# Attention groups in two parts of five chunks instead of five parts of two

## The diff under test

A group of G = 10 chunks is divided into PARTS = 2 parts of W = 5 chunks; it was divided into five parts of two. Each cast and each exponential covers 625 elements of a partition instead of 250, and the semaphores `left_ready`, `right_ready`, `used` and `powered` are one per part, so they hand over five chunks at a time. The buffers are as large as before. The constants are used in this phase alone.

```diff
@@ -23,7 +23,7 @@
 HALF = NB // 5
 G = 2 * HALF
 RING = 4
-PARTS = 5
+PARTS = 2
 W = G // PARTS
 S = 128
 
```

## What the kernel has to compute

```python
h = x @ Wn.T + bn
e = edge_attr @ We.T + be
xj = h[src].reshape(-1, H, C)
ee = e.reshape(-1, H, C)
a = jax.nn.leaky_relu(jnp.sum((xj + ee) * attn, axis=-1), NEG_SLOPE)
m = jax.ops.segment_max(a, dst, num_segments=N)
a = jnp.exp(a - m[dst])
denom = jax.ops.segment_sum(a, dst, num_segments=N)
a = a / (denom[dst] + 1e-16)
msg = (xj * a[..., None]).reshape(-1, H * C)
out = jax.ops.segment_sum(msg, dst, num_segments=N)
return jax.nn.relu(out)
```

## Baseline

| | |
|---|---|
| median of 3 runs | 4171.52 us (4168.4 to 4174.19) |
| profiled execution, its own time | 4176.29 us |
| its span | 4174.2 us |
| busy PE / DVE / ACT, share of the span | 78% / 61% / 41% |
| `att_power` (L2094, DVE) | 1190 instructions, 319.9 us, 343 ns each |
| exponential (L2041, ACT), 250 elements | 595 instructions, 242.8 us, 408 ns each |
| cast of `att_left` (L2038, ACT), 250 elements | 595 instructions, median 384 ns |
| `att_ps` products of chunks (L2020, PE) | 2380 passes, 312.9 us |
| `att_ps` products with the features (L1992, PE) | 1250 passes, 277.4 us |
| stretch of the attention sums | 2526 to 3184 us |

### One profiled run, no edit

How to read it: one execution, slowest core, us unless ns; L and a number is a source line. 1 busy time by engine, 2 the same in 40 slices (tenths; PEclk the granted TensorE clock), 3 DMA queues, 4 the chain that set the end, 5 groups by cost and what they waited for, 6 DMA issues and landing times. The chain is left out here.

```text
span 4174.2 us, 85095 instructions
## 1 busy us (share of the span) xinstructions
PE 3259.2 (78%) x18482; PEld 2414.6 (58%) x18483; DVE 2527.8 (61%) x7454; ACT 1719.2 (41%) x5557; POOL 1135.3 (27%) x908
## 2 busy tenths in 40 slices
PE   5555556988888867999743336899997799998988
PEld 4333335887787765767532225778886344544455
DVE  7999998988876753244588887777665200000454
ACT  1555553344445542011398866777763000000111
POOL 1788888888888300101000000000000000000002
PEclk9999999999999988999855558999999899999989
DMA  2444443667879864757665544433331443542047
GB/s 101 112 114 112 111 111 83 177 208 232 248 240 284 296 233 130 210 170 210 175 206 185 179 129 151 139 123 122 107 94 43 150 150 106 199 153 77 1 175 263
DMA packets 437986, 658.36 MB, mean 158 GB/s; under 512 B 98732, under 2 KB 294167, under 8 KB 437762
## 3 DMA queue, kind: packets, MB, share of 16 engines
q1 hardware_dynamic: 354306, 526.63, 40.4%
q10 hardware_dynamic: 53040, 121.95, 8.0%
q0 software_dynamic: 30544, 8.56, 2.8%
HBM read 440.04 MB, written 216.02 MB: 157 GB/s over the span
## 5 line engine op out<-in xcount | busy, mean ns | idle before, releaser
L1015 POOL DMA_INDIRECT slots<-all_B,put_index x800 | 1043.7, 1305 | 342.9 <-issue 238.1
L1897 POOL MEMSET c_T<- 128x28 f32 x1 | 0.1, 148 | 1971.9 <-POOLq L141 1971.9
L2445 DVE TENSOR_TENSOR upd_pre<-upd_po,upd_bias 125x512 f32<-125x512 f32 x25 | 17.3, 692 | 619.7 <-PE upd_po L2376 619.7
L1261 ACT ACTIVATE lm_raised<-lm_hot,srt_words 128x125 f32<-128x125 bf16 x1200 | 356.2, 385 | 78.6 <-DVE lm_top L1176 64.0
L989 PE MATMUL put_ps<-put_right_in,put_left_in 128*128 128x125 f32 x2380 | 334.4, 289 | 61.0 <-ACT put_left_in L848 60.3
L1296 PE MATMUL lm_ps<-lm_v,lm_node 125*128 x1220 | 170.1, 184 | 262.4 <-DVEq L1163 93.7
L2020 PE MATMUL att_ps<-att_right,att_left 128*125 128x125 f32 x2380 | 312.9, 285 | 67.7 <-ACT att_right L2041 54.6
L989 PEld LDWEIGHTS put_ps<-put_right_in,put_left_in 128*128 128x128 f32 x2380 | 294.4, 197 | 87.7 <-ACT put_left_in L848 72.6
L2020 PEld LDWEIGHTS att_ps<-att_right,att_left 128*125 128x125 f32 x2380 | 284.3, 191 | 92.2 <-issue 82.4
L2094 DVE SCALAR_TENSOR_TENSOR att_power<-soft_negated,srt_words,att_far 128x125 f32 (+1 forms) x1190 | 319.9, 343 | 3.6 <-ACT att_right L2041 3.3
L1598 PE MATMUL c_po<-c_halves,c_T 125*125 125x512 f32 x1250 | 320.1, 405 | 0.0
(11 more groups left out here) (394 smaller groups left out, 5760.3 us busy)
## 6 DMA issues: line engine op xcount, KB each, us to landing
c_T<-counts SPq DMA_DIRECT2D x255, 312.5 KB, 3.4
pair<-put_T ACTq DMA_DIRECT2D x125, 625.0 KB
hot<-put_hot SPq DMA_DIRECT2D x480, 160.0 KB
att_ring<-hot SPq DMA_DIRECT2D x240, 320.0 KB
gio_T<-pair SPq DMA_DIRECT2D x60, 1250.0 KB, 5.9
all_A<-in_edge_attr_dram SPq DMA_DIRECT2D x100, 448.0 KB
lm_planes<-src_rows SPq DMA_DIRECT2D x123, 320.0 KB, 3.8
counts<-put_T ACTq DMA_DIRECT2D x125, 312.5 KB
```

What stands on the lines that cost most here:

```text
L1015: nc.gpsimd.indirect_dma_start(slots, bass.IndirectOffsetOnAxis(index[:, C * g + j:C * g + j + 1], 0), stage[:, C * g + j, :], None).then_ ...
L1261: ins = nc.scalar.activation(raised[:, j % 2, c * P:(c + 1) * P], hot[:, j, c * S:c * S + P], ACT.Copy, scale=logit[:, ds(G * g + c, 1)])
```

## Forecast, written ahead of the run

VectorE was taken to set the attention's pace, with TensorE's tail after it: 0.1 + 0.74 + 0.1 + 1.34 = 2.28 us, 0.55 more a block, 14 us over 25 blocks, up to 27; forecast 4185 us, range 4173 to 4200.

## On the chip

The kernel needs nearly the same time, 0.42% more.

| | before | after |
|---|---|---|
| median | 4173.2 us (8 runs) | 4190.4 us (8 runs, 4184.42 to 4200.0) |
| ratio, 95% interval | | 1.0042, 1.003 to 1.0054 |
| profiled execution, its own time | 4176.29 us | 4196.73 us |
| its span | 4174.2 us | 4194.6 us |
| ScalarE busy | 1719.2 us | 1667.4 us |

The kernel became 0.42% slower, 17.2 us by the medians. ScalarE was busy 52 us less.

A forecast was written before the change was run, and what follows sets the result against it.

The forecast's parts named there:

- VectorE sets the pace, and ScalarE's saving does not show: Attention sums: VectorE's powers almost never wait for ScalarE, so ScalarE's 2.9 us per group against five times 0.385 + 0.41 stays hidden.
- The size of the tail: End of each block, last power to TensorE's last product: 2.28 us instead of 1.73, 0.55 more, 14 us over 25 blocks.
- The step that was incomplete: End of a block's last group: last exponential takes 0.74 us, then ten passes remain instead of four, 1.34 us.
- a late first part: TensorE falling behind with the first part as well: up to 1.1 us a block, 27 us.
- The slack inside a block: Within a block, freeing a part, casting, exponentiating and ten products take 2.9 us against a group of about 3.5 us.
- The other side: TensorE's 0.88 us gap before a group shrinks, saving 0.3 us a block: 4164 us; faster by over 0.2% had chance 0.10.

## Looking back

### Why the prediction came out right, and where it was incomplete

The prediction was 4185 us, with a range of 4173 to 4200, and a chance of 0.63 for a loss of more than 0.2%; measured were 4190.4 us, 0.42% more than before.

**The main cause.** Each of the 25 blocks of the attention ends with a hand-over that nothing overlaps on VectorE: it has written its last power and waits until ScalarE has exponentiated it and TensorE has multiplied it, before it can empty PSUM. With five chunks a part instead of two this wait grew from 49.0 to 62.3 us over the 25 blocks, 13.3 us, and the time from the first copy of PSUM to the last grew by 13.4 us. With exponentials and hand-overs of five chunks but short casts the wait was 64.0 us and the kernel 13.0 us slower; with parts of 2, 3, 3 and 2 chunks the wait was 47.0 us and the kernel as fast as before (ratio 0.9998, 0.9989 to 1.0007).

**VectorE sets the pace, and ScalarE's saving does not show.** Right. ScalarE was busy 52 us less, and the groups of a block still followed each other every 3.56 us, as before. The prediction counted ScalarE's durations, five times 0.385 + 0.41 = 3.98 us a group before. That would be more than the pace of 3.56 us, and it is not what ScalarE needs: its instructions overlap, a cast started 0.31 us after an exponential of 0.41 us had begun, and a pair followed a pair every 0.60 us, 3.0 us a group. So the durations fell by 131 us (472.0 to 340.6) and the busy time by 52 only. The Trainium skill, Perfetto Trace Analysis, section Optimizing Scalar/DVE Operations, says that grouping helps throughput if the engine is saturated, and that where ScalarE or VectorE is not saturated but causes bubbles elsewhere, breaking instructions up may let work complete sooner. The trace agrees: in the stretch of the attention (2526 to 3184 us) ScalarE was busy 73% of the time before, and its larger instructions made TensorE start 2.38 us after the powers instead of 1.73.

**The size of the tail.** The prediction took from the last power to the last product 2.28 us instead of 1.73, 0.55 more a block and 14 us in all. In a last group of a block TensorE ended 5.02 us after the powers began, and they take 2.68, so the tail measured 2.34 us instead of 1.73; over all blocks VectorE's wait grew by 13.3 / 25 = 0.53 us. The terms held too, with small errors that partly cancel: 0.03 us from the last power to the exponential (0.1 was estimated), 0.72 for the exponential (0.74), 0.25 from its end to the next pass (0.1), and 1.34 for the ten passes (1.34). Over the whole stretch the exponential of 625 elements took 0.725 us on average and the cast 0.706 (0.72 was estimated). The Trainium skill, ScalarE: Activation LUTs, section What ACT_TABLE_LOAD costs, gives 186 ns + 0.833 ns for each element for an instruction with immediate scale and bias, which would be an estimate of 0.707 us for 625 and 0.394 for 250; the trace has 0.725 and 0.408 for the exponential, a little more.

**The step that was incomplete.** The prediction laid the tail on the end of the group, the longer last exponential and the ten passes behind it. In the changed kernel that is indeed what holds TensorE last: it pauses for the second exponential, and its twenty passes take 2.64 us where 2.44 would do. But the runs show two limits, each enough for most of the loss. With parts of 5, 3 and 2 chunks, whose last part is as small as before, the kernel was still 10.6 us slower: TensorE starts 2.39 us after the powers, needs 2.44 us for its passes without a pause, and ends 1.26 us after the last exponential has ended, so it does not wait for that one. With parts of 2, 3 and 5 it was 16.8 us slower, there because of the end: it pauses for the last exponential and has ten passes left behind it. TensorE's passes take almost as long as the powers (2.44 us against 2.68), so a late start is hardly made up. The prediction mentioned a late first part only as something that might be added, up to 1.1 us a block in all. The two do not add: a block's wait grew by 0.39 us with the large part at the start alone, by 0.60 with it at the end alone, and by 0.53 with both.

**The slack inside a block.** Estimated as 2.9 us for a round of freeing, casting, exponentiating and multiplying, against 3.5. In the trace after, TensorE's groups that catch up follow each other in 3.16 us (from 2870.71 to 2873.87), so there was slack of 0.4 us against 3.56, less than the 0.6 that was estimated. The estimate had 0.1 us for all hand-overs; the trace has about 0.25 from the passes to the cast and again from the exponential to the passes. How near the edge this is was shown by casts of five chunks that each had to wait for six chunks' products: the round became 3.43 us, TensorE never caught up after its fifty passes with the features, and the kernel was 13.3 us slower although its tail in the first two blocks was shorter than before.

**The other side.** It was said that fewer semaphores might shrink TensorE's gap before a group and the tail with it. The gap was 0.91 us after and 0.88 before, so nothing of that came.

**What stays open.** The medians differ by 17.2 us, the interval of the ratio allows 13 to 23 us, and the attention accounts for 13 to 14. The profiled execution of the kernel after, 6 us slower than the median of its kernel, lost 6 us more behind the attention: it took 1019.5 us from the last copy of PSUM to the end, that of before 1013.5. TensorE's granted clock from 3240 to 3280 us was 0.62 in it and 0.83 in that of before (1 is full speed, 2.4 GHz), but neither this nor the later arrival explains the loss. The kernel with parts of 2, 3 and 5 made its last copy at 3175.06 us, as late as the changed kernel (3175.07), had a clock of 0.66 in that stretch, and took 1013.4 us from there to the end. So the 6 us may be scatter between executions; the cause of what the medians differ by beyond the attention, 3 to 4 us, is not shown.

### What to carry to other kernels

Before operations of an engine are made larger, ask whether that engine sets the pace; if it does not, the saving is lost, and what remains is the longer way through the pipeline each time the stage is drained, here 0.5 us in each of 25 blocks. Durations of one engine's instructions are not simply added up for this question: they can overlap, here by 0.1 us each. The price of larger instructions is read from the wait of whoever empties the result at the end of a block. Both ends of a group count: a large first part makes the next engine start late, a large last part makes it end late; if fewer and larger instructions are wanted, the middle can be made large and the two ends kept small, as with parts of 2, 3, 3 and 2 chunks, which cost nothing and, within the noise, gained nothing.

### What the runs showed that was not expected

A cast that is off the critical path still matters by its place and by what frees its buffer. With the exponentials left in parts of 2, 3, 3 and 2, two casts of 0.70 us in place of four short ones made VectorE's waits 53.5 us instead of 47.0, because the second cast stood in ScalarE's order ahead of an exponential whose powers were nearly there. And casts of five chunks that waited for six chunks' products cost as much as the whole change (13.3 us), in another way: TensorE's round of 3.43 us, against VectorE's 3.56, left it hardly any room to catch up.
